# Linear attention on eight cores: block-diagonal values filled by DMA, the block of values copied by GpSimd, state matmuls issued after the up-projection

## The chip, the cores and the metric

The kernel runs on eight cores of one Trainium2 chip. Time is device microseconds of the slowest core; less is better. Every core runs the same program: the batch has four sequences of 512 tokens, a pair of cores works on one sequence, and the two cores of a pair differ only in which half of the tokens they write out at the end. Everything is fp32.

## The reference, cut to what matters

A block of pooled attention, a sign-weight layer, four transformer layers with causal linear attention, and a mixture of experts follow each other, each with a residual and a layer norm. The change lies in the four layers:

```python
for l in range(4):                       # x: [tokens, 128], 16 heads of 8
    q, k, v = x @ Wq[l] + bq[l], x @ Wk[l] + bk[l], x @ Wv[l] + bv[l]
    q, k = elu(q) + 1, elu(k) + 1
    # per head, causal, in chunks:
    #   state = sum over earlier chunks of k^T v          ("before")
    #   scores = tril(q k^T) inside the chunk             ("within")
    att = (q @ state + scores @ v) / (q . sum of k up to here + 1e-6)
    x = ln(x + att @ Wo[l] + bo[l])
    x = ln(x + gelu(x @ W1[l] + b1[l]) @ W2[l] + b2[l])
```

## The kernel before

A unit is one layer of one half sequence (T = 256 tokens, NT = 2 tiles of 128). There are UNITS = 8 of them, u = 0 to 7; unit u uses layer u // 2 and group u % 2. The chunk is C = 32 tokens, so a unit has NC = 8 chunks and a tile of 128 tokens has RT = 4 of them. Channels are written 32j + 8g + d (four j, four g, d in a head of 8), so a head is a pair (j, g).

The engines run five programs written by hand, joined by semaphores; each executes strictly in the order of its loop. Iteration u of the loop does the attention of unit u and, woven into it, the norm and the MLP of unit u - 1. On TensorE: projections of unit u (L396, L407, L401), fillers that keep it busy (`keep_clock`, L332), keys to tokens (L321), first norm of u - 1 to features (L492), state matmuls (L423), up-projection of u - 1 (`mlp_up`, L503), scores of chunks 0 to 3 (L435), denominators (L443), down-projection (`mlp_down`, L513), scores of chunks 4 to 7, attention to earlier chunks (`attend_before`, L464), denominators to features (L451), attention within the chunk (`attend_within`, L474), second norm to features (L522), output projection (L483). Unit 1 differs: its keys and queries are projected within iteration 0 and its first scores stand ahead of the norm.

The values of a unit reach SBUF as `v_tm` (tokens on partitions), written by VectorE (`bias_values`, L1004, semaphore `s_v`). Two rearranged forms are made of them:

- `v_blk`, where partitions 32r to 32r + 31 of each tile keep only chunk r. It is the moving operand of the state matmuls. ScalarE makes it with four copies (`block_values`, L774) between the exp of the queries (L759) and the copy of the keys (L768).
- `values_g`, where chunk n has a block for each g on partitions 32g to 32g + 31. It moves data between partition quarters: 16 copies for the pairs (r, g), by `spread_values` (L288). GpSimd makes the first eight (`spread_first_values`), VectorE the last eight (`spread_last_values`). It is the stationary operand of `attend_within`, with 32 adjacent columns for each j.

After `block_values` ScalarE copies the keys (L768), writes the first norm of u - 1 in features (`x1T`, L763), makes `queries_j` with four copies (L780), loads the table of GELU (L825), runs four GELUs (`hidden`, L785), loads the other table back (L829) and handles the denominators (L791, L797) and `xT` (L801). VectorE normalises (L891), makes kT and qT (L990 to L999), a running sum (L1017), three blocks of `keys_g` (L1011), then the prefix of the states (L1023 to L1030), its eight value copies, the masked scores (L1037) and the inverse denominators (L1050). GpSimd makes the reciprocal standard deviation (L1341, L1343), the residual of the first norm (L1323, L1326), the fourth block of `keys_g` (L1300), `qk_sum` (L1318) and its eight value copies. SyncE issues the loads and, at the end, the two stores; it waits in between.

The PSUM bank of the denominators is shared with the states, so `denominators` waits until VectorE has read the states (semaphore `s_kv`, L1023). `attend_before` takes its stationary operand with a step of eight elements, `attend_within` with adjacent ones:

```python
before = state[q, u % 2, :, n - 1] if n else state[q, (u - 1) % 2, :, NC - 1]      # attend_before
pe.matmul(o_ps[q, n * C:(n + 1) * C], before, qT[...], ...)
pe.matmul(o_ps[q, n * C:(n + 1) * C], values_g[:, u % 2, n, j, :, :], probs[...], ...)   # attend_within
```

Of the kernel before, what the change touches and what calls it, by code (L numbers as in the profile page):

```python
# [11 lines left out]
D = 128  # L12
# [9 lines left out]
C = 32  # L22
# [16 lines left out]
def build(nc, a, out):  # L39
# [6 lines left out]
    with ctx:  # L46
        def sb(name, shape, dt=f32):
            return ctx.enter_context(nc.sbuf_tensor(name, shape, dt))
# [60 lines left out]
        kT = sb("kT", [128, 2, T])  # L109
        keys_g = sb("keys_g", [128, 2, NC, 4, C])  # L110
        queries_j = sb("queries_j", [128, 2, NC, 4, C])
        values_g = sb("values_g", [128, 2, NC, 4, 4, HD])
        keys_tm = sb("keys_tm", [128, 2, NT, 128])
        v_tm = sb("v_tm", [128, 2, NT, 128])
        v_blk = sb("v_blk", [128, 2, NT, RT, 128])
# [99 lines left out]
        def over_tiles(row):  # L215
# [33 lines left out]
        s_qe, s_ke, s_qm, s_km, s_q, s_k, s_v, s_vb, s_vg, s_vd, s_kg, s_kp, s_qj, s_ktm = (  # L249
            sem(n) for n in ("s_qe", "s_ke", "s_qm", "s_km", "s_q", "s_k", "s_v", "s_vb", "s_vg", "s_vd", "s_kg",  # L250
                             "s_kp", "s_qj", "s_ktm"))
        s_kv, s_kc, s_st, s_ks, s_qk, s_p, s_den, s_inv, s_iw, s_iT, s_att = (
            sem(n) for n in ("s_kv", "s_kc", "s_st", "s_ks", "s_qk", "s_p", "s_den", "s_inv", "s_iw", "s_iT", "s_att"))
        s_y1, s_bn1, s_mv1, s_lv1, s_rs1, s_z1, s_x1T, s_h = (
# [26 lines left out]

        one_row = ones[:, 0:1].broadcast_to([128, T])

        def spread_values(eng, u, r, g):

            src = v_tm[C * r:C * r + C, u % 2].rearrange("p t (j g d) -> p t j g d", j=4, g=4)
            dst = values_g[C * g:C * g + C, u % 2].rearrange("p (t r) j g d -> p t r j g d", r=RT)
            return eng.tensor_copy(dst[:, :, r, :, g, :], src[:, :, :, g, :])  # L288

        @block.sync  # L290
        def _(sp):

            x_v = a["x"].rearrange("(g t p) d -> g p t d", p=128, t=NT)
            for g in range(G):
                sp.dma_start(x_in[:, g], x_v[g]).then_inc(ld_x[g], 16)
                if g == 0:
                    sp.dma_start(cols0[:, :], a["cols0"]).then_inc(ld_c0, 16)
                    sp.dma_start(w0[:, :, :], a["w0"].rearrange("n i o -> i n o")).then_inc(ld_w0, 16)
            sp.dma_start(cols_l[:, :, :], a["cols_l"].rearrange("l i n -> i l n")).then_inc(ld_a, 16)
            sp.dma_start(w_qkv[:, :, :, :], a["w_qkv"].rearrange("l n i o -> i l n o")).then_inc(ld_a, 16)  # L300
            sp.dma_start(rows_l[:, :, :, :], rows_of(a["rows_l"])).then_inc(ld_a, 16)
            sp.dma_start(rows0[:, :, :], rows_of(a["rows0"])).then_inc(ld_r0, 16)
            sp.dma_start(w_o[:, :, :], a["w_o"].rearrange("l i o -> i l o")).then_inc(ld_o, 16)
            sp.dma_start(w_1[:, :, :], a["w_1"].rearrange("l i f -> i l f")).then_inc(ld_1, 16)
            sp.dma_start(w_2[:, :, :, :], a["w_2"].rearrange("l (f p) d -> p l f d", p=128)).then_inc(ld_2, 16)
            sp.dma_start(half_col[:, :], rows_of(a["half"])).then_inc(ld_e, 16)
            sp.dma_start(gate_w[:, :], a["gate_w"]).then_inc(ld_e, 16)
            sp.dma_start(we_1[:, :, :], a["we_1"].rearrange("e i f -> i e f")).then_inc(ld_e, 16)
            sp.dma_start(we_2[:, :, :, :], a["we_2"].rearrange("e (f p) d -> p e f d", p=128)).then_inc(ld_e, 16)

            o_v = out.rearrange("(g p) d -> g p d", p=128)
            for g in range(G):
                sp.wait_ge(e_z, g + 1)
                sp.dma_start(o_v[g], result[:, g, :]).then_inc(st_out, 16)
            sp.wait_ge(st_out, 16 * G)

        @block.tensor
        def _(pe):
# [146 lines left out]
                                  start=(n == first), stop=False, skip_group_check=True)  # L465

            def attend_within(u):
                pe.wait_ge(s_vg, 8 * (u + 1))
                pe.wait_ge(s_vd, 8 * (u + 1))
                for n in range(NC):  # L470
                    pe.wait_ge(s_p, 2 * u + n // 4 + 1)
                    for j in range(4):
                        q = slice(32 * j, 32 * j + 32)
                        mm = pe.matmul(o_ps[q, n * C:(n + 1) * C], values_g[:, u % 2, n, j, :, :],  # L474
                                       probs[:, u % 2, n, q], start=False, stop=True, skip_group_check=True)
                mm.then_inc(pe_o, 1)

# [111 lines left out]
            for u in range(UNITS + 1):  # L589
                if u < UNITS:  # L590
                    if u != 1:
                        project_keys(u)
                    project_values(u)
                    if u != 1:
                        project_queries(u)
                        keep_clock(5)
                if u == 0:
                    ffn_to_tokens(1)
                if u < UNITS:
                    keys_to_tokens(u)  # L600
                if u == 1:
                    keep_clock(8)
                    scores(u, 0)
                if u == UNITS:
                    keep_clock(12)
                if u:
                    norm1_to_features(u - 1)
                if u == UNITS:
                    keep_clock(3)
                if u < UNITS:  # L610
                    states(u)
                if u == 0:
                    keep_clock(4)
                    norm_to_features(5, 0).then_inc(p_x2, 1)
                    keep_clock(0)
                if u:
                    mlp_up(u - 1, (0, 1))
                    mlp_up(u - 1, (2, 3))
                if u < UNITS:
                    if u != 1:  # L620
                        scores(u, 0)
                    denominators(u)
                if u:
                    mlp_down(u - 1, (0, 1))
                    if u == UNITS:
                        own_to_features(0)
                    mlp_down(u - 1, (2, 3))
                if u < UNITS:
                    scores(u, 1)
                    if u == 0:  # L630
                        project_keys(1)
                    attend_before(u)
                    spread_denominators(u)
                    attend_within(u)
                    if u == 0:
                        project_queries(1)
                    keep_clock(1)
                if u and u - 1 < UNITS - G:
                    norm2_to_features(u - 1)
                if u < UNITS:  # L640
                    output(u)
# [31 lines left out]
        def _(act):  # L673
# [96 lines left out]
            def block_values(u):  # L770
                act.wait_ge(s_v, u + 1)
                for r in range(RT):
                    q = slice(C * r, C * r + C)
                    act.activation(v_blk[q, u % 2, :, r, :], v_tm[q, u % 2], ACT.Copy).then_inc(s_vb, 1)  # L774

            def spread_queries(u, j):

                act.wait_ge(s_q, u + 1)
                q = slice(32 * j, 32 * j + 32)
                act.activation(queries_j[q, u % 2, :, j, :], qT[q, u % 2].rearrange("p (n c) -> p n c", c=C),  # L780
                               ACT.Copy).then_inc(s_qj, 1)
# [23 lines left out]
            for u in range(UNITS + 1):  # L805
# [3 lines left out]
                if u == 1:  # L809
                    for j in range(4):  # L810
                        spread_queries(u, j)
                if u < UNITS:
                    block_values(u)
                    keys_to_tokens(u)
                if u == 0:
                    rstd0(5)
# [63 lines left out]
        def _(dve):  # L880
# [160 lines left out]
            def spread_last_values(u):  # L1041
                for k in range(8):
                    spread_values(dve, u, 2 + k // 4, k % 4).then_inc(s_vd, 1)
# [75 lines left out]
            for u in range(UNITS + 1):  # L1119
# [21 lines left out]
                    norm0(5)  # L1141
                if u < UNITS:
                    prefix_states(u)
                    spread_last_values(u)
                    mask_scores(u, 0)
                    invert_denominators(u)
                if u:
# [100 lines left out]
        def _(pool):  # L1248
# [54 lines left out]
            def spread_first_values(u):  # L1303

                pool.wait_ge(s_v, u + 1)
                pool.wait_ge(s_kp, u + 1)
                pool.wait_ge(s_qk, u + 1)
                if u:
                    pool.wait_ge(s_r1, u)
                for k in range(8):  # L1310
                    if k:
                        pool.wait_ge(s_vg, 8 * u + k)
                    spread_values(pool, u, k // 4, k % 4).then_inc(s_vg, 1)

            def weigh_key_sums(u):
                pool.wait_ge(s_ks, u + 1)
# [38 lines left out]
            for u in range(UNITS):  # L1355
                if u == 1:
                    spread_last_keys(u)
                if u:
                    rstd1(u - 1)
                    residual1(u - 1)  # L1360
                if u != 1:
                    spread_last_keys(u)
                weigh_key_sums(u)
                spread_first_values(u)
                pool.wait_ge(s_vg, 8 * (u + 1))
                if u < G:
                    block_residual(u)
                    pool.tensor_tensor(x2b[:, u], x2[:, u], over_tiles(rows0[:, 2, :]), ALU.add).then_inc(s_x2b, 1)
# [91 lines left out]
```

## Time and profile before

| | before |
|---|---|
| median of 3 runs | 200.43 us (198.65 to 200.52) |
| span of the profiled execution, slowest core | 197.2 us |
| spans of the eight cores | 194.2 to 197.2 us |
| busy PE / DVE / ACT / POOL in that execution | 167.9 / 152.0 / 110.1 / 92.2 us |
| stretch from one `xT` of ScalarE to the next (102.57 to 117.51) | 14.94 us |

The profile is of one execution; its own time is its span, the profile gives no other. The median of the timed runs is 3.2 us above the span, which is what lies around the first and last instruction and the scatter of runs. PE is TensorE, PEld its weight loads, DVE VectorE, ACT ScalarE, POOL GpSimd, SP SyncE. Times in the timelines are microseconds from the span's start. Instructions of fp32 matmuls come in pairs, so 32 matmuls are x64.

### The profile page before, as it was taken

Reading aid. Unit: us, or ns where it says so; the run is one execution under the profiler, and the core shown is the slowest. Engines: PE = TensorE matmul, PEld = TensorE weight load, DVE = VectorE, ACT = ScalarE, POOL = GpSimd, SP = SyncE. Lnnn points to the kernel's source line nnn. Section 1 sums busy time; section 2 is a strip of 40 time slices with the busy share of each in tenths; the row PEclk is TensorE's granted clock in tenths of the full one; section 3 lists DMA queues with packets and bytes.
Section 4 is the critical chain, followed back from the end, with each engine's and each line's share of the span. In section 5 each row is a group of like instructions: output and inputs, shape, how many; then the busy total and the mean of one; then the engine's idle time right before and its main releaser. Section 6 shows DMA issues by size and latency. Waiting matters only on the chain.

```text
span 197.2 us, 5427 instructions; the slowest of 8 cores (194.2 to 197.2 us)
## 1 busy us (share of the span) xinstructions
PE 167.9 (85%) x2142; PEld 148.1 (75%) x2142; DVE 152.0 (77%) x474; ACT 110.1 (56%) x229; POOL 92.2 (47%) x205
## 2 busy tenths in 40 slices
PE   6464389698998898898898898898899999999992
PEld 6242257587986886886886886886888899999891
DVE  2587837977779969969969969969979473899962
ACT  3363246337928928928938937937923446543240
POOL 7981401814866546546546546746616434100032
PEclk9998557979999999999999999999999999999968
DMA  3998999900000000000000000000000000000000
GB/s 79 249 265 248 299 277 338 261 9 0 3 3 0 0 5 3 0 3 0 3 3 0 0 3 5 3 3 0 3 3 0 3 2 0 3 0 0 3 0 27
DMA packets 7849, 10.40 MB, mean 53 GB/s; under 512 B 1168, under 2 KB 4624, under 8 KB 7696
## 3 DMA queue, kind: packets, MB, share of 16 engines
q1 hardware_dynamic: 7824, 10.06, 17.8%
q8 instruction: 17, 0.28, 0.6%
q14 instruction: 8, 0.07, 0.1%
HBM read 9.93 MB, written 0.13 MB: 51 GB/s over the span
## 4 chain that ended last, share of the span: by engine, by line
PE 40%; ACT 25%; DVE 24%; issue 3%; POOL 3%; DMA 2%; SPq 1%; POOLq 0%; DVEq 0%
PE bank L513 8%; ACT v_blk L774 6%; ACT queries_j L780 6%; PE bank L435 5%; PE bank L464 4%; ACT L825 4%; DVE q_exp L1189 4%; DVE top_half L1186 3%; PE bank L396 3%; PE bank L474 3%; ACT hidden L785 3%; DVE bn L883 2%; DMA x_in<-in_x 2%; PE bank L332 2%; POOL rs L1343 2%
## 5 line engine op out<-in xcount | busy, mean ns | idle before, releaser
L332 PE MATMUL bank<-ident 128*128 128x128 f32 x172 | 26.7, 300 | 1.5 <-POOL ident L1254 1.5
L332 PEld LDWEIGHTS bank<-ident 128*128 128x128 f32 x172 | 24.5, 211 | 2.6 <-POOL ident L1254 1.5
L1341 POOL TENSOR_TENSOR lv<-mv,ln_eps 128x2 f32<-128x2 f32 x20 | 4.0, 198 | 36.4 <-DVE mv L886 36.4
L288 POOL COPY values_g<-v_tm 32x64 f32<-32x64 f32 x64 | 17.2, 268 | 5.1 <-POOL qk_sum L1318 1.7
L513 PE MATMUL bank<-w,hidden 128*128 128x128 f32 x128 | 16.6, 281 | 3.3 <-ACT hidden L785 3.3
L435 PE MATMUL bank<-queries_j,keys_g 128*128 128x128 f32 x128 | 17.9, 285 | 0.7 <-ACT xT L723 0.6
L513 PEld LDWEIGHTS bank<-w,hidden 128*128 128x128 f32 x128 | 15.0, 192 | 4.3 <-ACT hidden L785 4.3
L562 PE MATMUL bank<-we,hidden 128*128 128x128 f32 x128 | 18.1, 290 | 0.0
L435 PEld LDWEIGHTS bank<-queries_j,keys_g 128*128 128x128 f32 x128 | 16.5, 198 | 1.6 <-issue 1.1
L862 ACT ACTIVATE hidden<-bank 128x512 f32<-128x512 f32 x16 | 9.5, 597 | 14.0 <-PE bank L555 14.0
L555 PE MATMUL bank<-ownT,we 128*128 128x128 f32 x128 | 16.7, 276 | 0.0
L562 PEld LDWEIGHTS bank<-we,hidden 128*128 128x128 f32 x128 | 16.6, 204 | 0.0
L288 DVE COPY values_g<-v_tm 32x64 f32<-32x64 f32 x64 | 14.5, 227 | 2.0
L503 PE MATMUL bank<-x1T,w 128*128 128x256 f32 x64 | 15.9, 392 | 0.0
L555 PEld LDWEIGHTS bank<-ownT,we 128*128 128x128 f32 x128 | 15.4, 192 | 0.0
L1343 POOL TENSOR_TENSOR rs<-lv,minus_half 128x2 f32<-128x2 f32 x20 | 14.1, 703 | 1.6
L1011 DVE TENSOR_SCALAR keys_g<-kT,same_g 128x256 f32<-128x256 f32 x24 | 14.0, 638 | 0.0
L780 ACT ACTIVATE queries_j<-qT 32x256 f32<-32x256 f32 x32 | 13.1, 410 | 1.5 <-DVE qT L999 0.9
L503 PEld LDWEIGHTS bank<-x1T,w 128*128 128x128 f32 x64 | 11.5, 189 | 3.0 <-ACT x1T L763 1.5
L774 ACT ACTIVATE v_blk<-v_tm 32x256 f32<-32x256 f32 x32 | 13.1, 410 | 0.6
L785 ACT ACTIVATE hidden<-bank,cols_l 128x256 f32<-128x256 f32 x32 | 12.7, 474 | 0.1
L891 DVE TENSOR_SCALAR z<-y,mv,rs 128x128 f32<-128x128 f32 x28 | 8.4, 342 | 4.2 <-POOL rs L1343 4.2
(196 smaller groups left out, 381.7 us busy)
## 6 DMA issues: line engine op xcount, KB each, us to landing
we<-in_we SPq DMA_DIRECT2D x1, 2048.0 KB, 9.2
rows_l<-in_rows_l SPq DMA_DIRECT2D x1, 1792.0 KB, 14.3
w<-in_w SPq DMA_DIRECT2D x1, 1024.0 KB, 15.8
w_qkv<-in_w_qkv SPq DMA_DIRECT2D x1, 768.0 KB, 8.4
x_in<-in_x SPq DMA_DIRECT2D x2, 128.0 KB, 3.6
w<-in_w SPq DMA_DIRECT2D x1, 256.0 KB, 4.6
w_o<-in_w_o SPq DMA_DIRECT2D x1, 256.0 KB, 13.8
rows<-in_rows SPq DMA_DIRECT2D x1, 192.0 KB, 12.1
```

The source lines that it names most:

```text
L288: return eng.tensor_copy(dst[:, :, r, :, g, :], src[:, :, :, g, :])
L332: pe.matmul(banks[bank][:, 0:128], ident[:, :], ident[:, :], start=True, stop=True)
L435: mm = pe.matmul(s_ps[i][:, k * 128:(k + 1) * 128], keys_g[:, u % 2, n, :, :], queries_j[:, u % 2, n, :, :], start=True, stop=True)
L503: mm = pe.matmul(h_ps[f], w_1[:, layer(u), f * 128:(f + 1) * 128], x1T[:, u % 2], start=True, stop=True)
L513: mm = pe.matmul(y2_ps[:, t * 128:(t + 1) * 128], hidden[:, u % 2, f, t * 128:(t + 1) * 128], w_2[:, layer(u), f, :], start=(f == 0 and t ...
L555: mm = pe.matmul(u_ps[i % 3][:, f * 128:(f + 1) * 128], we_1[:, e, f * 128:(f + 1) * 128], ownT[:, g, :], start=True, stop=True)
L562: mm = pe.matmul(y_ps(i), h_e[:, i % 4, f * 128:(f + 1) * 128], we_2[:, i % E, f, :], start=(f == 0), stop=(f == NF - 1))
L774: act.activation(v_blk[q, u % 2, :, r, :], v_tm[q, u % 2], ACT.Copy).then_inc(s_vb, 1)
L780: act.activation(queries_j[q, u % 2, :, j, :], qT[q, u % 2].rearrange("p (n c) -> p n c", c=C), ACT.Copy).then_inc(s_qj, 1)
L785: act.activation(hidden[:, u % 2, f], h_ps[f], ACT.Gelu, bias=cols_l[:, layer(u), 6 + f:7 + f])\
L1011: dve.tensor_scalar(keys_g[:, u % 2, :, g, :], kT[:, u % 2].rearrange("p (n c) -> p n c", c=C), same_g[:, g:g + 1], None, ALU.mult).then_i ...
L1343: pool.tensor_tensor(rs, lv, minus_half[:, :], ALU.pow).then_inc(s_rs, 1)
```

## The change

The columns of Wv and of its bias are permuted on the host, so that `v_tm` holds channel 32j + 8g + d at position (8g + d) * 4 + j. The 32 values of one g are then adjacent, and `values_g` takes them as they are. For units 1 to 7 SyncE fills `values_g` with 16 DMAs of 32 partitions x 2 tiles x 32 values (128 bytes a run) as soon as `v_tm` is there; VectorE and GpSimd copy nothing for it. Unit 0 keeps its 16 copies. `attend_within` picks every fourth column. `v_blk` is made by GpSimd for units 1 to 7, right behind the reciprocal deviation of u - 1 and ahead of the residual, with a source step of four elements; ScalarE keeps it for unit 0. The residual of the first norm moves behind `qk_sum`. On TensorE the state matmuls of units 1 to 7 move from ahead of the up-projection to behind it.

```diff
-        values_g = sb("values_g", [128, 2, NC, 4, 4, HD])
+        values_g = sb("values_g", [128, 2, NC, 4, 4 * HD])
+        s_vq = [sem(f"s_vq{p}") for p in range(2)]
+        def block_of(u, r):
+            return v_blk[C * r:C * r + C, u % 2, :, r, :].rearrange("p t (j m) -> p t j m", j=4)
+        def values_of(u, r):
+            return v_tm[C * r:C * r + C, u % 2].rearrange("p t (m j) -> p t j m", j=4)
+        def spread_blocks(u, r, g):
+            src = v_tm[C * r:C * r + C, u % 2, :, 4 * HD * g:4 * HD * (g + 1)]
+            dst = values_g[C * g:C * g + C, u % 2].rearrange("p (t r) g m -> p t r g m", r=RT)
+            return dst[:, :, r, g, :], src
+        def move_values(sp, u):
+            sp.wait_ge(s_v, u + 1)
+            for r in range(RT):
+                for g in range(4):
+                    dst, src = spread_blocks(u, r, g)
+                    sp.dma_start(dst, src).then_inc(s_vq[u % 2], 16)
...
+            for u in range(1, UNITS):
+                move_values(sp, u)
...
             def attend_within(u):
-                pe.wait_ge(s_vg, 8 * (u + 1))
-                pe.wait_ge(s_vd, 8 * (u + 1))
+                if u:
+                    pe.wait_ge(s_vq[u % 2], 16 * 4 * RT * ((u + 1) // 2))
+                else:
+                    pe.wait_ge(s_vg, 8)
+                    pe.wait_ge(s_vd, 8)
...
-                        mm = pe.matmul(o_ps[q, n * C:(n + 1) * C], values_g[:, u % 2, n, j, :, :],
+                        mine = values_g[:, u % 2, n].rearrange("p g m -> p (g m)")[:, j::4]
+                        mm = pe.matmul(o_ps[q, n * C:(n + 1) * C], mine,
...
-                if u < UNITS:
+                if u == 0:
                     states(u)
...
                     mlp_up(u - 1, (2, 3))
+                if 1 <= u < UNITS:
+                    states(u)
...
+                if u == 0:
+                    block_values(u)
                 if u < UNITS:
-                    block_values(u)
                     keys_to_tokens(u)
...
-                    spread_last_values(u)
+                    if u == 0:
+                        spread_last_values(u)
...
+            def block_values(u):
+                pool.wait_ge(s_v, u + 1)
+                pool.wait_ge(s_rs1, u)
+                for r in range(RT):
+                    if r:
+                        pool.wait_ge(s_vb, RT * u + r)
+                    pool.tensor_copy(block_of(u, r), values_of(u, r)).then_inc(s_vb, 1)
...
                     rstd1(u - 1)
-                    residual1(u - 1)
+                    block_values(u)
+                    pool.wait_ge(s_vb, RT * (u + 1))
                 if u != 1:
                     spread_last_keys(u)
                 weigh_key_sums(u)
-                spread_first_values(u)
-                pool.wait_ge(s_vg, 8 * (u + 1))
+                if u:
+                    residual1(u - 1)
+                else:
+                    spread_first_values(u)
+                    pool.wait_ge(s_vg, 8)
...
-        "w_qkv": np.stack([at["Wq"], at["Wk"], at["Wv"]], axis=1),
+        "w_qkv": np.stack([at["Wq"], at["Wk"], at["Wv"][:, :, by_g]], axis=1),
```

## Rows read from the trace of the kernel before

**Rows 1.** The page: granted clock of TensorE in 40 slices, in tenths

```profile
PEclk9998557979999999999999999999999999999968
```

**Rows 2.** Chain of work that ended last, one unit: start us, us, what

```profile
102.57 0.57 ACT xT L801
...
105.27 0.30 ACT v_blk L774
...
106.91 0.38 ACT keys_tm L768
...
107.32 0.56 ACT x1T L763
...
109.52 1.28 ACT L825
...
111.71 2.05 PE bank L513 x16
...
114.65 1.12 PE bank L464 x64
...
116.14 0.69 PE bank L474 x50
```

**Rows 3.** Timeline of PE, same unit: start us, us, line, what, count [idle before]

```profile
105.94 0.49 PE L492 MATMUL bank<-ident,z 128*128 128x128 f32 x2
107.35 0.65 PE L423 MATMUL bank<-v_blk,keys_tm 128*32 128x128 f32 x16 [0.92 <-ACT keys_tm L768]
107.94 1.99 PE L503 MATMUL bank<-x1T,w 128*128 128x256 f32 x8
109.77 1.05 PE L435 MATMUL bank<-queries_j,keys_g 128*128 128x128 f32 x8
```

**Rows 4.** Timeline of DVE, same unit

```profile
104.37 0.42 DVE L1004 TENSOR_TENSOR v_tm<-bank,rows_l 128x256 f32<-128x256 f32 x1
...
105.45 0.59 DVE L891 TENSOR_SCALAR z<-y,mv,rs 128x128 f32<-128x128 f32 x2
107.34 1.97 DVE L1011 TENSOR_SCALAR keys_g<-kT,same_g 128x256 f32<-128x256 f32 x3
110.77 1.87 DVE L288 COPY values_g<-v_tm 32x64 f32<-32x64 f32 x8
```

**Rows 5.** Timelines of PE and DVE, unit 1, and a step of its chain

```profile
48.17 0.38 PE L492 MATMUL bank<-ident,z 128*128 128x128 f32 x2
...
49.99 0.42 DVE L1023 TENSOR_TENSOR kv<-bank,same_g_wide 128x256 f32<-128x256 f32 x1 [1.24 <-PE bank L423]
...
52.28 1.88 PE bank L513 x16
```

**Rows 6.** GpSimd by shape: busy us, mean ns of one

```profile
L1300 POOL TENSOR_SCALAR keys_g<-kT,same_g 128x256 f32<-128x256 f32 x8 | 4.1, 519 | 12.7 <-DVE kT L992 12.7
...
L1276 POOL COPY same_g_wide<-same_g 128x256 f32<-128x256 f32 x1 | 0.4, 396 | 0.1
```

**Rows 7.** Timelines of DVE and POOL near 8 us

```profile
8.21 0.91 DVE L891 TENSOR_SCALAR z<-x_in,mv,rs 128x128 f32<-128x128 f32 x2 [0.60 <-ACT rs L679]
...
8.02 0.95 POOL L1281 MEMSET v_blk<- 128x1024 f32 x1
```

**Rows 8.** One line's instructions, 75 to 120 us: duration ns min/median/max

```profile
L464 PEld LDWEIGHTS bank<-qT,state x184: 131/153/156, 84.8 to 115.5; 32*32 32x32 f32 x184
...
L474 PEld LDWEIGHTS bank<-probs,values_g x192: 106/109/113, 86.3 to 116.6; 128*32 128x32 f32 x192
```

**Rows 9.** DMA issues: timeline of SP, then KB and us from issue to landing

```profile
23.54 0.43 SPq L307 DMA_DIRECT2D gate_w<-in_gate_w  x1
24.02 0.43 SPq L308 DMA_DIRECT2D we<-in_we  x1
...
out<-y_b SPq DMA_DIRECT2D x2, 64.0 KB, 1.5
...
cols<-in_cols SPq DMA_DIRECT2D x1, 3.5 KB, 3.1
```

More of the change, by code:

```diff
@@ L282, in build @@
         one_row = ones[:, 0:1].broadcast_to([128, T])
-        def spread_values(eng, u, r, g):
-            src = v_tm[C * r:C * r + C, u % 2].rearrange("p t (j g d) -> p t j g d", j=4, g=4)
-            dst = values_g[C * g:C * g + C, u % 2].rearrange("p (t r) j g d -> p t r j g d", r=RT)
-            return eng.tensor_copy(dst[:, :, r, :, g, :], src[:, :, :, g, :])
+        def block_of(u, r):
[6 more added lines that the diff above has]
+            return dst[:, :, r, g, :], src
+        def spread_values(eng, u, r, g):
+            dst, src = spread_blocks(u, r, g)
+            return eng.tensor_copy(dst, src)
+        def move_values(sp, u):
+            sp.wait_ge(s_v, u + 1)
+            for r in range(RT):
+                for g in range(4):
+                    dst, src = spread_blocks(u, r, g)
+                    sp.dma_start(dst, src).then_inc(s_vq[u % 2], 16)
         @block.sync
@@ L609, in _ @@
                     keep_clock(3)
-                if u < UNITS:
+                if u == 0:
                     states(u)
-                if u == 0:
                     keep_clock(4)
@@ L773, in block_values @@
                     q = slice(C * r, C * r + C)
-                    act.activation(v_blk[q, u % 2, :, r, :], v_tm[q, u % 2], ACT.Copy).then_inc(s_vb, 1)
+                    act.activation(block_of(u, r), values_of(u, r), ACT.Copy).then_inc(s_vb, 1)
             def spread_queries(u, j):
@@ L1305, in spread_first_values @@
                 pool.wait_ge(s_v, u + 1)
[L1306 to L1309, printed above, removed]
                 for k in range(8):
                     if k:
-                        pool.wait_ge(s_vg, 8 * u + k)
+                        pool.wait_ge(s_vg, k)
                     spread_values(pool, u, k // 4, k % 4).then_inc(s_vg, 1)
+            def block_values(u):
[5 more added lines that the diff above has]
+                    pool.tensor_copy(block_of(u, r), values_of(u, r)).then_inc(s_vb, 1)
             def weigh_key_sums(u):
@@ L1427 @@
     b1 = at["b1"].reshape(L, NF, 128).transpose(0, 2, 1)
+    by_g = np.arange(D).reshape(4, 4 * HD).transpose(1, 0).reshape(D)
     no_bias = np.zeros_like(at["bo"][:1])
@@ L1433 @@
         "rows0": np.stack([at["bo"][0], at["gf"], at["bef"]]),
-        "w_qkv": np.stack([at["Wq"], at["Wk"], at["Wv"]], axis=1),
+        "w_qkv": np.stack([at["Wq"], at["Wk"], at["Wv"][:, :, by_g]], axis=1),
         "cols_l": np.concatenate([np.stack([at[n] for n in ("bq", "bk", "g1", "be1", "g2", "be2")], axis=2), b1],
                                  axis=2),
-        "rows_l": np.stack([at["bv"], at["g1"], at["be1"], at["b2"], at["g2"], at["be2"],
+        "rows_l": np.stack([at["bv"][:, by_g], at["g1"], at["be1"], at["b2"], at["g2"], at["be2"],
                             np.concatenate([at["bo"][1:], no_bias])], axis=1),
```

## The prediction

> **What bounds the kernel now.** I read the page first. TensorE's granted clock is at its upper level, 2.4 GHz, in all middle slices [rows 1]; so nothing there is to be had from the clock, and a saved microsecond is worth one. Then I read the chain of waits over one unit [rows 2]. A unit is a closed loop of 14.94 us from `xT` to `xT`. After the exp of the queries the chain lies on ScalarE: four copies of `v_blk` from 105.27, the copy of the keys at 106.91, `x1T` at 107.32, four copies of `queries_j`, the table load at 109.52 and two GELUs. At 111.71 it passes to TensorE with the down-projection and stays there (scores, `attend_before`, `attend_within`) to the next `xT`. The eight value copies of VectorE and of GpSimd are in no link of it: VectorE makes its eight from 110.77 to 112.64 [rows 4], while ScalarE has its GELUs and TensorE the down-projection. So two things matter: how far ScalarE's chain moves up without its four copies, and what the changed TensorE instructions cost.
>
> **ScalarE's copies.** Without them the keys could be copied at once, but `x1T` waits for its transposes, which end at 105.94 + 0.49 = 106.43 [rows 3]. With a wake-up of some 0.1 us `x1T` starts at 106.54, where it started at 107.32 [rows 2]: the chain gains 0.78 us a unit, not the 1.64 us from 105.27 to 106.91. Everything behind, up to `attend_within`, moves up by as much if nothing new is late.
>
> **State matmuls behind the up-projection.** The up-projection needs 109.77 - 107.94 = 1.83 us [rows 3]. It starts at 107.16 instead of 107.94 and ends at 108.99; the states add 0.65 us at most [rows 3], so the scores can start at 109.5 to 109.65, before at 109.77. They also need VectorE's `keys_g`, done at 107.34 + 1.97 = 109.31 [rows 4]. The scores of eight instructions take 0.9 to 1.05 us [rows 3], so the denominators stand at 110.5 or later; VectorE's read of the states (0.42 [rows 5]) is over by then, and the down-projection can follow at 110.93, when the GELUs allow it. The move costs nothing in units 2 to 7, its cover being the scores. In unit 1 the scores are already done, and the cover is gone: `x1T` cannot start before 48.17 + 0.38 = 48.55 [rows 5] plus 0.1; 0.56 for it, 1.83 for the up-projection, 0.65 for the states, 0.5 for VectorE's read and 0.35 for the denominators lead to 52.5, and the down-projection started at 52.28 [rows 5]. I take a loss of 0.2 us in unit 1.
>
> **GpSimd's copies of the block of values.** A copy of 32 x 256 is not in the trace. Lower bound 0.40 us (copy of 128 x 256 from a broadcast source), upper bound 0.75 us (half over the 128 x 256 tensor-scalar of 0.52 us) [rows 6]; a step of four elements at the source speaks against the lower end. I take 0.52, with 0.05 between two, 2.3 us for the four. They follow the reciprocal deviation, which releases VectorE's z at 105.45 [rows 4], and end at 107.8; the states want them at 108.99. Queued behind them are the fourth block of `keys_g`, `qk_sum` and the residual; they end near 108.3, 109.1 and 110.9, ahead of the scores, the denominators and VectorE's second residual sum (113.0). So their own length is hidden, with 1 us of cover.
> What is not hidden is that they run beside VectorE's z. The trace has such a pair [rows 7]: z at 8.21 beside a memset of GpSimd that ran from 8.02 to 8.97; two z took 0.91 us, ending 0.15 us after the memset, where two alone take 0.59 [rows 4]. `keys_g` beside GpSimd takes 1.97 us for three. Now z and the first copy start together. If VectorE comes first, z loses nothing; if GpSimd does, z ends one copy later at most, about +0.3 us. I take +0.15, which leaves 0.63 us a unit.
> The page "Advanced Engine Details and Errata" of the Trainium skill, section "SBUF Cachelines", says that SBUF reads come in lines of 16 bytes and that an access pattern needs two hits on a line to hide the latency; a step of four fp32 has one. The trace has no GpSimd copy with such a step; by that rule the copies lie nearer their upper bound.
>
> **`attend_within` with every fourth column.** Its instructions take 0.69 us of the chain; the 64 of `attend_before`, whose stationary operand has a step of eight elements, take 1.12 us [rows 2]. One weight load is 109 ns against 153 ns [rows 8], both of 32 columns. The two differ in rows used too (128 against 32), so the step need not be the cause: the cost is between 0 and 0.43 us a unit. I take 0.43, because the surplus is in the load, which more columns explain and more rows don't, and no other row is nearer. It falls on the chain in all eight units: attention and the next `xT` both stand behind it. The skill's rule of two hits, quoted above, fits that load: by it the step of four pays as the step of eight does.
>
> **The DMAs.** SyncE waits for `v_tm`, ready at 104.37 + 0.42 = 104.8 [rows 4], then issues 16. An issue holds its queue 0.43 us and the next starts 0.48 us after it [rows 9]. The last starts at 104.85 + 15 x 0.48 = 112.05. From issue to landing a store of this kernel takes 1.5 us, a small load from memory 3.1 us [rows 9]; both bound it: 113.6 to 115.2. TensorE will want them at 116.14 - 0.63 = 115.5. They are hidden, at the upper bound by 0.3 us. No queue but SyncE's is passed, and SyncE has nothing else to do until the end.
>
> **VectorE and GpSimd without 16 value copies.** VectorE's 1.87 us [rows 4] and GpSimd's eight copies go, off the chain: nothing, since the inverse denominators then wait for nothing later than ScalarE's table loads, and the second residual sum for the down-projection. The permutation costs no instruction. Unit 0 keeps its copies.
>
> **Sum.** Units 2 to 7: 6 x 0.63 = 3.8 us gained. Unit 1: 0.2 lost. `attend_within`: 8 x 0.43 = 3.4 lost. Net gain 0.2 us: a span of 197.0 instead of 197.2. Around the profiled span lie 3.2 us to the median of 200.43; they stay. Forecast 200.2 us.
>
> **The rivals.**
> - *The step costs nothing* on the weight loads. For it: 32 rows against 128 is a real difference between the rows. Against it: it is the load that is longer. Then the gain is 3.8 - 0.2 = 3.6, with z first 4.5: 196.8 us.
> - *GpSimd's copies hold VectorE up* (the other side: slower). The place is VectorE from z to the third block of `keys_g`. If a copy takes 0.75 us, z waits for the first, ready at 106.4, the minimum of the queries for the second (from 107.0), and qT, which ScalarE's `queries_j` need at 107.1, comes at 107.6. The sum of keys and `keys_g` follow beside the rest and GpSimd's `qk_sum` comes at 110.2, and the down-projection at 111.6, 0.1 before its old start. Gain 6 x 0.1 - 0.2 - 3.4 = -3.0: 203.4 us. It decides from about 0.65 us a copy, where qT passes 107.1 by more than z's delay. For it: the pair of [rows 7] and the 1.97 us of [rows 4]; against it: 0.52 us for a larger tensor-scalar.
> - *The DMAs are late.* With 0.56 us from issue to issue and 3.1 to land, the last is there at 104.85 + 8.4 + 3.1 = 116.35, 0.85 us after 115.5, in seven units: 200.2 + 6 = 206 us. Breaking even is near 0.5 us at the slow landing. Against it: the landing of 3.1 was one from memory.
> - *Freeing ScalarE frees nothing.* It would take z later by 0.78; that is the second rival's mechanism and counted there.
>
> **How the numbers follow.** Chances: forecast 0.42 (own range 198.6 to 202.2, from the halves of z's delay and of the step's cost), free step 0.30, contention 0.16, late DMAs 0.12. The range is 196.4 to 203.8: below lie the luckiest of the free step (0.06), above most of the late DMAs and the worst of the contention (0.13). A change of under 1%, 2 us, is about what a measurement of this kernel cannot tell from none. Faster by more: nearly all of the free step and 0.04 of the forecast, 0.31. Slower by more: 0.14 of the contention, 0.10 of the DMAs and 0.04 of the forecast, 0.28. Within 1%: 0.41.
>
> **What would show it.** ScalarE: `x1T` starts within 0.15 us of the end of its transposes, and the stretch from `xT` to the first GELU is 0.5 to 0.8 us shorter. VectorE: two z take 0.6 to 0.9 us. TensorE: weight loads of `attend_within` near 150 ns and its 64 instructions in 1.1 us; at 109 ns and 0.69 us the first rival holds. GpSimd: four copies in 2.1 to 2.6 us. SyncE: sixteen issues in under 8 us, and no idle time of TensorE ahead of `attend_within`. The forecast is wrong if TensorE waits there, or if the down-projection waits for the denominators instead of the GELUs.

## The result, and the profile after

| | before | after |
|---|---|---|
| median, 5 runs each | 200.43 us | 216.4 us |
| ratio of the undisturbed runs | | 1.07, 95% interval 1.062 to 1.078 |
| spans of the eight cores in the profiled execution | 194.2 to 197.2 us | 205.2 to 214.7 us |
| busy DVE / ACT, slowest core | 152.0 / 110.1 us | 145.2 / 100.3 us |

The change makes the kernel slower by 7%. I forecast no change, with a range up to 203.8 us. In the five runs some executions had one half of the chip at a lower clock; the ratio leaves those out, and the two that remain are 213.0 and 214.8 us. The page is of core 6, the slowest; the timelines below are of core 0.

From the page after, the granted clock, the chain by engine, and the costliest issue:

```profile
PEclk9757559999999969996996999999999999999978
...
DVE 28%; SPq 28%; PE 24%; DMA 9%; issue 5%; POOL 3%; ACT 2%; POOLq 0%; DVEq 0%; ACTq 0%
...
values_g<-v_tm SPq DMA_DIRECT2D x112, 8.0 KB, 1.8
```

ScalarE, which held 25% of the chain before, holds 2% of it. SyncE's queue and the DMAs hold 37%. And the clock, which in [rows 1] stood at 9 throughout the middle, falls in several slices. The chain of waits of core 0 from the ninth issue of a unit on (start us, us, what); the first issue of that unit starts at 92.39:

```profile
97.49 0.60 SPq L309
98.08 0.43 issue
98.51 0.59 SPq L309
99.10 0.05 issue
99.15 0.68 SPq L309
99.83 0.05 issue
99.88 1.62 SPq L309
...
102.82 0.60 SPq L309
103.43 0.04 issue
103.47 1.77 DMA values_g<-v_tm
105.24 0.04 issue
105.29 1.20 PE bank L502 x59
...
110.08 0.44 DVE v_tm L1034
110.51 0.02 issue
110.53 0.58 SPq L309
```

An issue takes 0.60 us and the next starts 0.64 us after it; the rows of the loads had 0.43 and 0.48 [rows 9]. Single ones take longer, here 1.62 us. The sixteenth starts at 103.47 and has landed 1.77 us after its start, and only then does `attend_within` start. The unit is now a loop of its own: values, sixteen issues, landing, `attend_within`, output projection, the next unit's projections, values. Three timelines of core 0 show what TensorE, VectorE and GpSimd do (last column: idle time before it):

```profile
105.29 1.21 PE L502 MATMUL bank<-probs,values_g 128*32 128x32 f32 x64 [1.45 <-DMA values_g<-v_tm]
106.42 0.80 PE L356 MATMUL bank<-ident 128*128 128x128 f32 x2
...
107.44 1.06 PE L511 MATMUL bank<-w_o,attT 128*128 128x128 f32 x4
108.30 1.22 PE L420 MATMUL bank<-xT,w_qkv 128*128 128x256 f32 x2
```

```profile
111.14 1.16 DVE L921 TENSOR_SCALAR z<-y,mv,rs 128x128 f32<-128x128 f32 x2
```

```profile
110.88 2.11 POOL L1349 COPY v_blk<-v_tm 32x256 f32<-32x256 f32 x3
```

TensorE stands idle for 1.45 us, and what follows runs slowly. Busy time by stretch on the same core (columns: stretch, its length, busy time of PE, PEld, DVE, ACT, POOL, then the granted clock, DMA share and GB/s):

```profile
105.30:106.50 1.20, 1.20 (x65) 1.14 (x65) 0.00 (x0) 0.00 (x0) 0.74 (x1) 0.85 0.05 14
106.50:109.80 3.30, 3.30 (x14) 3.02 (x15) 1.55 (x6) 0.81 (x2) 0.02 (x1) 0.54 0.00 0
110.00:113.00 3.00, 2.39 (x17) 1.79 (x15) 2.85 (x8) 1.18 (x4) 2.69 (x4) 1.00 0.04 6
```

The granted clock falls to 0.54 of full, which is mostly the lower level of 1.2 GHz, right after the wait: the output projection takes 1.06 us there, 0.71 before. The length of the wait alone does not decide it. On core 0 the clock falls behind the waits of 1.45 and 1.35 us and not behind those of 1.30 and 1.67 us; on core 6 it falls three times, behind 1.36, 2.79 and 2.21 us. The four cores on which it never falls within the layers (1, 2, 3 and 5) have spans of 205.2 to 206.5 us, the four on which it does 207.6 to 214.7, and the slowest core decides. In the run of 213.0 us, too, the longest core (211.3 us) has the lowest mean clock, 0.925, and the shortest (202.8 us) has 0.964. TensorE's waits for these DMAs add up to between 3.3 us (core 3) and 8.2 us (core 6).

The weight loads of `attend_within`, against [rows 8] (duration ns min/median/max):

```profile
L502 PEld LDWEIGHTS bank<-probs,values_g x512: 134/157/168, 38.5 to 158.1; 128*32 128x32 f32 x171
```

### The profile page after: what moved, and what is told of

Same layout as the page of the kernel before. It is cut to its first block, busy times and chain, and to the rows that moved or that the text cites. A ratio compares the mean times of both kernels' runs of the same rounds, so it can differ in the third digit from the quotient of the medians.

```text
span 214.7 us, 5418 instructions; the slowest of 8 cores (205.2 to 214.7 us)
## 1 busy us (share of the span) xinstructions
PE 178.6 (83%) x2142; PEld 155.7 (73%) x2142; DVE 145.2 (68%) x418; ACT 100.3 (47%) x201; POOL 97.4 (45%) x177
## 4 chain that ended last, share of the span: by engine, by line
DVE 28%; SPq 28%; PE 24%; DMA 9%; issue 5%; POOL 3%; ACT 2%; POOLq 0%; DVEq 0%; ACTq 0%
SPq L309 27%; DMA values_g<-v_tm 7%; PE bank L502 5%; DVE bn L913 4%; DVE q_exp L1220 3%; DVE top_half L1217 3%; PE bank L511 2%; PE bank L356 2%; POOL rs L1379 2%; DMA x_in<-in_x 2%; PE bank L590 2%; DVE mv L916 2%; PE bank L345 2%; DVE y L1091 1%; PE bank L541 1%
## 5 line engine op out<-in xcount | busy, mean ns | idle before, releaser
L356 PE MATMUL bank<-ident 128*128 128x128 f32 x172 | 28.3, 312 | 1.5 <-POOL ident L1285 1.5
L356 PEld LDWEIGHTS bank<-ident 128*128 128x128 f32 x172 | 25.9, 221 | 2.7 <-POOL ident L1285 1.5
L1349 POOL COPY v_blk<-v_tm 32x256 f32<-32x256 f32 x28 | 21.1, 753 | 2.2
L531 PE MATMUL bank<-x1T,w 128*128 128x256 f32 x64 | 15.9, 392 | 4.7 <-ACT x1T L792 4.7
L459 PEld LDWEIGHTS bank<-queries_j,keys_g 128*128 128x128 f32 x128 | 15.5, 191 | 2.3 <-issue 2.3
L921 DVE TENSOR_SCALAR z<-y,mv,rs 128x128 f32<-128x128 f32 x28 | 14.1, 544 | 4.3 <-POOL rs L1379 3.9
L502 PE MATMUL bank<-probs,values_g 128*32 128x32 f32 x512 | 9.8, 232 | 8.6 <-DMA values_g<-v_tm 8.2
L531 PEld LDWEIGHTS bank<-x1T,w 128*128 128x128 f32 x64 | 11.5, 189 | 7.4 <-ACT x1T L792 5.3
L502 PEld LDWEIGHTS bank<-probs,values_g 128*32 128x32 f32 x512 | 8.7, 156 | 10.5 <-DMA values_g<-v_tm 9.8
L1379 POOL TENSOR_TENSOR rs<-lv,minus_half 128x2 f32<-128x2 f32 x20 | 14.6, 729 | 1.6
L1085 DVE TENSOR_TENSOR attT<-bank,inv_T 128x256 f32<-128x256 f32 x8 | 3.4, 425 | 13.9 <-PE bank L502 13.9
```

Source lines behind the costliest of these rows:

```text
L356: pe.matmul(banks[bank][:, 0:128], ident[:, :], ident[:, :], start=True, stop=True)
L459: mm = pe.matmul(s_ps[i][:, k * 128:(k + 1) * 128], keys_g[:, u % 2, n, :, :], queries_j[:, u % 2, n, :, :], start=True, stop=True)
L502: mm = pe.matmul(o_ps[q, n * C:(n + 1) * C], mine, probs[:, u % 2, n, q], start=False, stop=True, skip_group_check=True)
L531: mm = pe.matmul(h_ps[f], w_1[:, layer(u), f * 128:(f + 1) * 128], x1T[:, u % 2], start=True, stop=True)
L921: dve.tensor_scalar(dst[:, t, :], src[:, t, :], mv[:, t, 0:1], rs[:, t:t + 1], ALU.subtract, ALU.mult).then_inc(s_z, 1)
L1349: pool.tensor_copy(block_of(u, r), values_of(u, r)).then_inc(s_vb, 1)
```

## The experiments

**Fewer DMAs.** The changed kernel with the DMAs of the last, the last two or the last three r left out (for three: `range(1)`):

```diff
-            for r in range(RT):
+            for r in range(1):
...
-                    pe.wait_ge(s_vq[u % 2], 16 * 4 * RT * ((u + 1) // 2))
+                    pe.wait_ge(s_vq[u % 2], 16 * 4 * ((u + 1) // 2))
```

> The changed kernel with only the four DMAs of r = 0 in units 1 to 7; the other twelve are left out, so values_g is wrong there. Theory 1: as eight DMAs within 1 us, 201 to 204 us, since both are in time; this is what the rest of the change is worth by itself. Rival (cost by number of DMAs): 3 us below the run with eight.

> The changed kernel with the twelve DMAs of r = 0 to 2 in units 1 to 7; the four of r = 3 are left out, so values_g is wrong there. Theory, lateness: 12 x 0.64 + 1.8 = 9.5 us from the values to the last landing, and TensorE wants them some 11.5 us after them in the run with four DMAs: in time, 205 us as with four. Rival, each DMA costs by itself (112 DMAs more than none, 84 between sixteen and four a unit, 8.8 us): about 211 us.

> The same with eight DMAs (r = 0, 1), the other eight left out and not copied by any engine. Lateness: 205 us. Cost by number: 208 us. Against the earlier run with eight DMAs and VectorE's eight copies (209.8 us) it also gives the price of those copies behind the late states: 4 to 5 us if that was theirs.

| DMAs a unit | 16 | 12 | 8 | 4 |
|---|---|---|---|---|
| median us | 213.0, 214.8 | 206.3 | 206.3 | 205.1 |
| ratio to before (interval) | 1.070 (1.062 to 1.078) | 1.032 (1.026 to 1.038) | 1.032 (1.028 to 1.036) | 1.029 (1.023 to 1.034) |

Twelve cost what eight cost, and with four it is the same within the intervals; only the last four matter. So the DMAs cost by being late, not by their number: about 4% or 8 us. The count bears it out. With four DMAs the values are ready at 109.46 and TensorE starts `attend_within` at 120.98, 11.5 us later, without a wait. The time to landing counts from the start of an issue, so sixteen regular ones need 15 x 0.64 + 1.8 = 11.4 us, twelve 8.8. (The expectations that say 12.0 and 9.5 us count one pitch too many.) Sixteen just fit, with no cover at all: on core 3, in the unit whose issues start at 127.5, all are regular, the last landing comes 11.2 us after the values, and TensorE doesn't wait. It waits where something is irregular. In the unit shown, the first and the last issue are 11.1 us apart and not 9.6, 1.5 us more by three longer steps, and the wait is 1.45. In unit 2 of core 0 (59.4 to 69.0) all issues are regular, but one DMA lands only 3.1 us after its issue starts, and the wait is 1.30. Twelve have the same irregular ones, with issues up to 2.6 us and landings up to 4.1, and 2.6 us of cover for them: no wait. Issues and landings with sixteen and with four (the last line of each: from issue to landing, us):

```profile
L309 SPq DMA_DIRECT2D values_g<-v_tm x112: 585/597/1623, 43.1 to 155.4; - x112
...
DMA to landing us min/median/max: 1.7/1.8/3.3
```

```profile
L309 SPq DMA_DIRECT2D values_g<-v_tm x28: 585/586/734, 47.4 to 142.5; - x28
...
DMA to landing us min/median/max: 1.8/1.8/2.2
```

What makes single issues long and single landings late was not tried. With sixteen they come to the waits of 3.3 to 8.2 us a core and to the clock that falls behind some of them; with twelve, eight or four there is neither within the layers. The runs of this table compute wrong values from unit 1 on, since the copies that are left out are made by nobody; only their time is read.

**The DMAs undone, wholly or by half.** Wholly, cut to what matters; by half, `move_values` keeps r = 0, 1 and VectorE makes its eight copies in every unit:

```diff
-            for u in range(1, UNITS):
-                move_values(sp, u)
...
-                    if u == 0:
-                        spread_last_values(u)
+                    spread_last_values(u)
...
-                else:
-                    spread_first_values(u)
-                    pool.wait_ge(s_vg, 8)
+                spread_first_values(u)
+                pool.wait_ge(s_vg, 8 * (u + 1))
```

> The changed kernel with its 16 DMAs a unit undone: eight copies on VectorE behind the prefix of the states, eight on GpSimd behind the residual. Layout, step of four in attend_within, block of values on GpSimd and order of the state matmuls stay. Theory 1, the sixteen DMA issues are what is late (0.64 us from issue to issue, 16 of them and 1.8 us to land make 12.0 us, where the kernel leaves 10.7): the wait of TensorE ahead of attend_within (5 to 8 us in all) and its knock-on go, and 201 to 205 us is left, a little over before, for the step and for z beside GpSimd. Rival, the loss is GpSimd's copies and the step: 210 us or more stay.

> The changed kernel with eight DMAs a unit (r = 0, 1) and VectorE's eight copies for r = 2, 3 again. Theory 1: 8 x 0.64 + 1.8 = 6.9 us from the values to the last landing, long before attend_within; TensorE does not wait there, 201 to 205 us. Rival (the DMAs cost by being in flight, not by being late, half of them half of it): about 207 us.

Measured: 209.9 us (ratio 1.052, 1.049 to 1.056) and 209.8 us (1.050, 1.046 to 1.054). Both lie above what I expected, and no DMA is late in either. The chain of the run with eight DMAs shows where it went:

```profile
116.16 0.62 PE bank L447 x16
116.77 0.02 issue
116.80 0.44 DVE kv L1053
...
117.95 0.69 DVE state L1060
118.65 0.03 issue
118.68 0.18 DVE values_g L301
...
120.43 0.69 DVE probs L1067
121.12 0.11 DVE den L1078
```

VectorE reads the states, which now come late, and then makes its eight copies; the denominators wait behind them. ScalarE waits for the inverse denominators 17.3 us in all, against 5.7 with eight DMAs and no copies. Against that run (206.3 us, ratio 1.032) the copies cost 1.8%, 3.5 us.

**States behind the up-projection, alone.** On the kernel before:

```diff
-                if u < UNITS:
-                    states(u)
                 if u == 0:
+                    states(u)
                     keep_clock(4)
...
                     mlp_up(u - 1, (2, 3))
+                if 1 <= u < UNITS:
+                    states(u)
```

> The kernel before with the state matmuls of units 1 to 7 behind the up-projection, nothing else. My forecast said the move costs nothing, but with the first runs in hand: VectorE reads the states only then, still has its eight value copies behind them, and the inverse denominators and the second residual sum come later. Theory: 0.4 to 1 us a unit, 203 to 206 us. Rival, as forecast: 200.4 us or, since the up-projection no longer waits for the states' inputs, a little less.

Measured: 206.7 us, ratio 1.032 (1.029 to 1.036). VectorE waits for the states, and ScalarE waits for VectorE's inverse denominators, 15.1 us in all, where the same waits of the kernel before add up to 5.5 us. The late sum on VectorE, and the waits of ScalarE (us in all, count, us of the longest):

```profile
115.75 0.42 DVE L1024 TENSOR_TENSOR kv<-bank,same_g_wide 128x256 f32<-128x256 f32 x1 [1.12 <-PE bank L423]
```

```profile
ACT inv_wide L792 <- DVE inv_den L1051: 15.1, 8, 4.1
```

**The step alone.** On the kernel before: the values permuted, the same copies by the same engines, and

```diff
-                        mm = pe.matmul(..., values_g[:, u % 2, n, j, :, :], ...)
+                        mine = values_g[:, u % 2, n].rearrange("p g m -> p (g m)")[:, j::4]
+                        mm = pe.matmul(..., mine, ...)
...
-                    act.activation(v_blk[q, ...], v_tm[q, u % 2], ACT.Copy)
+                    act.activation(v_blk[q, ...], v_tm[q, u % 2].rearrange("p t (m j) -> p t j m", j=4), ACT.Copy)
```

> The kernel before with one part of the change alone: values permuted, attend_within takes every fourth column, copies by the same engines at the same places. My forecast's term: weight loads of 153 ns for 109, 0.43 us a unit in eight units, 203.9 us. Rival (the step is free): 200.4 us and 109 ns.

Measured: 214.0 us, ratio 1.071 (1.066 to 1.075), four times the surcharge I expected. The loads came to 157 ns as foretold, but ScalarE reads with the step too:

```profile
L775 ACT ACTIVATE v_blk<-v_tm 32x256 f32<-32x256 f32 x32 | 21.2, 661 | 0.6
L782 ACT ACTIVATE queries_j<-qT 32x256 f32<-32x256 f32 x32 | 13.1, 410 | 1.5 <-DVE qT L1001 0.9
```

Four such copies a unit are 1.0 us longer, and on the chain. With 0.43 us for `attend_within` that is 11.4 us over eight units, of 14.7 measured. TensorE meanwhile idles 1.78 us ahead of the states, where it idled 0.92 [rows 3], and its clock falls in one or more units of every core. On the slowest core the up-projection behind that wait takes 23.0 us in all, where the kernel before has 15.9 (its line, then this run's):

```profile
L503 PE MATMUL bank<-x1T,w 128*128 128x256 f32 x64 | 15.9, 392 | 0.0
```

```profile
L504 PE MATMUL bank<-x1T,w 128*128 128x256 f32 x64 | 23.0, 523 | 0.0
```

That the clock is the whole rest is my reading; no run separates it. A wait of such length need not bring it down: in the run with the states moved alone, core 7 waits 1.37 us ahead of its up-projections and its clock stays up through units 2 to 7.

**Adjacent columns.** The run with four DMAs, with `[:, 32 * j:32 * j + 32]` for `[:, j::4]`; the columns are then the wrong ones, and only the time is read.

> The run with four DMAs (twelve of sixteen left out), and attend_within takes 32 adjacent columns instead of every fourth, so both values_g and its use are wrong; only the access of TensorE's weight load changes against that run (205.1 us). Theory, the step is the cause of the longer loads: back to 109 ns a load and 0.69 us a unit, 3.4 us less, 201.7 us. Rival, the surplus comes from something else in attend_within: 205 us.

Measured: 200.7 us, ratio 1.003 (1.000 to 1.007), and the load is back:

```profile
L502 PEld LDWEIGHTS bank<-probs,values_g x512: 106/109/113, 41.4 to 147.5; 128*32 128x32 f32 x171
```

Each run goes by its own runs of the kernel before (199.3 and 200.4 us), so the ratios compare better than the medians: 1.029 less 1.003 is 2.6%, 5 us (4.4 by the medians), of which 8 x 0.43 = 3.4 are the loads themselves; where the other 1 to 1.6 us lie is open. The rival "The step costs nothing" is ruled out.

**The copies behind z.** The run with four DMAs, and in GpSimd's `block_values`

```diff
-                pool.wait_ge(s_rs1, u)
+                pool.wait_ge(s_z1, NT * u)
```

> The run with four DMAs, and GpSimd waits for VectorE's z of the first norm before its four copies of the block of values. Theory, each z waits for a whole GpSimd copy of 0.75 us: two z take 0.6 us instead of 1.5, x1T comes 0.8 us earlier in a unit; the copies (3.2 us) now end near the end of the up-projection and hand back some of it: 201 to 203 us against 205.1. Rival, z is slow for another reason: z stays at 1.5 us and the time at 205 us or above.

Measured: 201.8 us, ratio 1.006 (1.003 to 1.009), 2.3% or 4.5 us less than with four DMAs alone (3.3 us by the medians). VectorE and GpSimd in the run with four DMAs:

```profile
110.25 1.49 DVE L921 TENSOR_SCALAR z<-y,mv,rs 128x128 f32<-128x128 f32 x2
...
110.35 3.22 POOL L1349 COPY v_blk<-v_tm 32x256 f32<-32x256 f32 x4
```

and with the copies behind z:

```profile
108.05 0.60 DVE L921 TENSOR_SCALAR z<-y,mv,rs 128x128 f32<-128x128 f32 x2
...
108.78 3.08 POOL L1349 COPY v_blk<-v_tm 32x256 f32<-32x256 f32 x4 [0.77 <-DVE z L921]
...
112.00 0.64 PE L447 MATMUL bank<-v_blk,keys_tm 128*32 128x128 f32 x16 [0.32 <-POOL v_blk L1349]
```

Two z take 1.49 us beside the copies and 0.60 without. Each ends with a copy: the first two copies run from 110.35 to 110.98 and from 111.04 to 111.66, the two z from 110.25 to 111.06 and from 110.99 to 111.75. The price of the new place is 0.32 us of TensorE waiting for the last copy. In seven units 0.89 less 0.32 is 4.0 us.

**A version that beats both.** From the kernel before, with neither permutation nor DMA. ScalarE's copies of r = 0, 1 stay, in the time in which it would wait for the transposed keys; r = 2, 3 go to GpSimd behind z, and its residual behind `qk_sum`; the states go behind the up-projection; and four of VectorE's eight value copies go to ScalarE behind its second table load. Cut:

```diff
-                for r in range(RT):
+                for r in range(RT if u == 0 else 2):
...
+            def spread_few_values(u):
+                for g in range(4):
+                    act.activation(dst[:, :, 3, :, g, :], src[:, :, :, g, :], ACT.Copy).then_inc(s_va, 1)
...
-                for k in range(8):
+                for k in range(8 if u == 0 else 4):
...
+            def block_values(u):
+                pool.wait_ge(s_v, u + 1)
+                pool.wait_ge(s_z1, NT * u)
+                for r in (2, 3):
+                    pool.tensor_copy(v_blk[q, u % 2, :, r, :], v_tm[q, u % 2]).then_inc(s_vbp, 1)
```

> From the kernel before, without the permutation and without DMAs: ScalarE keeps the first two copies of the block of values, which fit the time in which it waits for the transposed keys; GpSimd makes the other two behind z; states behind the up-projection; VectorE keeps four value copies, ScalarE makes four behind its second table load, GpSimd its eight behind the residual. Theory: no step, no z beside a copy, nothing on VectorE late, so the 0.78 us of ScalarE's chain that I forecast are had in six units: 195 to 198 us. Rival: ScalarE's four copies or VectorE's order make the denominators late and 200 us stays.

Measured: 196.2 us, ratio 0.978 (0.972 to 0.985), so 1.5 to 2.8% faster than before. ACT, DVE, POOL and PE in one unit:

```profile
104.12 0.84 ACT L780 ACTIVATE v_blk<-v_tm 32x256 f32<-32x256 f32 x2
105.08 0.38 ACT L774 ACTIVATE keys_tm<-bank 128x256 f32<-128x256 f32 x1
105.49 0.56 ACT L769 ACTIVATE x1T<-bank,cols_l 128x256 f32<-128x256 f32 x1
...
104.40 0.59 DVE L905 TENSOR_SCALAR z<-y,mv,rs 128x128 f32<-128x128 f32 x2
...
105.13 0.85 POOL L1333 COPY v_blk<-v_tm 32x256 f32<-32x256 f32 x2 [0.80 <-DVE z L905]
...
104.88 0.49 PE L497 MATMUL bank<-ident,z 128*128 128x128 f32 x2
```

`x1T` starts 0.12 us after the transposes end (104.88 + 0.49 = 105.37), z takes 0.59 us, and a GpSimd copy without the step is 0.42 us. From one copy of the keys to the next, 105.08 to 119.31, are 14.23 us; before the unit had 14.94. In six units that is 4.3 us, and 4.2 were measured.

> The version with split copies (196.2 us), with four fillers of TensorE instead of five ahead of the transposed keys. The chain of that version runs through the fillers, and kT is there 0.3 us before they end: up to 0.2 us a unit, 195 to 196 us. Rival: ScalarE's two copies end only 0.1 us before the keys come, so nothing is gained, and with TensorE idle longer its clock may fall: 196.2 us or more.

The edit is `keep_clock(4)` for `keep_clock(5)` behind the projection of the queries. Measured: 195.7 us, ratio 0.979 (0.974 to 0.983); no difference from the version above. The 0.2 us a unit that I expected at most would be under 1%, less than these intervals can tell.

## Why the prediction was wrong

**What held.** The chain lay on ScalarE and TensorE, and freeing ScalarE's copies is worth what was worked out from the end of the transposes, not the 1.64 us of the copies: the version with split copies had 0.71 us a unit of the 0.78. The step was the cause of the longer load: 153 ns were assumed from `attend_before`, 157 measured, 1.1 us a unit. The section "SBUF Cachelines" of the page "Advanced Engine Details and Errata" of the Trainium skill, with its two hits to a line of 16 bytes, agrees with that, and with ScalarE's 661 against 410 ns and GpSimd's 753 against 418.

**The step that failed: the DMAs.** "An issue holds its queue 0.43 us and the next starts 0.48 us after it" was taken from loads from memory; the moves within the core's memory took 0.60 and 0.64. The usual landing, 1.8 us, lay inside the bounds; the latest, 3.3 us on core 0, above them. So a regular chain took 15 x 0.64 + 1.8 = 11.4 us, where the sum had 8.8 to 10.4 and a use 10.7 us after the values. The use itself came only 11.4 to 11.5 us after them, because the rest of the change gained nothing. That left the regular chain just in time and without cover, and each long issue or late landing became a wait of TensorE. "They are hidden" was wrong by 3.3 to 8.2 us of waiting a core, and the lateness costs the 8 us between four DMAs and sixteen. TensorE's wait there is one of the two signs that the prediction names for being wrong. The rival "The DMAs are late" was the right mechanism at 0.12, by the pitch. It took every DMA of a unit to be regular, and it lacked the fallen clock, which I priced at nothing, since no saved time could come from it: a clock that is already at its upper level can still be lost.

**The step that failed next: z beside GpSimd.** I took 0.52 us a copy and a loss of 0.15 us, as if only one of the two could meet. A copy took 0.75 us on the average, the upper bound, and each z ended only with one: 1.49 us for two in most units, 0.9 more than alone. With four DMAs `x1T` starts 4.93 us after `xT` (107.24 to 112.17), before 4.75 (102.57 to 107.32): nothing of the 0.78 us was left, and that run without the step stands at 200.7 us, as before. This is the second rival by its cause and its point of decision (0.65 us a copy), but not by its path. It had z wait for one copy and the loss run through qT and `queries_j`; in the run with four DMAs both z wait, and the chain runs from z to `x1T` and the up-projection, while qT is done before `queries_j` start. So its price of 203.4 us lies near the 205.1 of that run in part by luck. The page "SBUF — State Buffer" of the Trainium skill, section "Who interferes with whom", says that GpSimd's ports are VectorE's second pair, and that where an instruction of VectorE uses that pair too, the one issued first keeps it for its whole length while the other is blocked. The 1.49 us against 0.60 agree with it; no run here shows the ports themselves.

**Two zeros that held only together.** "The move costs nothing" and "VectorE without its copies: nothing" each fail where the other is missing. The move by itself, with the copies kept, costs 6.3 us, and VectorE's copies behind the moved states 3.5 us. With both changes, in the run with four DMAs, ScalarE's waits for the inverse denominators add up to 5.8 us, as the 5.5 before: no cost is seen, and the sum was not hurt. But I named the scores as the cover of the move, and the cover is that VectorE's copies are gone.

**The sum again.** The forecast of 200.2 us held 3.4 for the step (4.4 to 5 measured, 1 to 1.6 more) and a gain of 3.8 on ScalarE that didn't come; that makes 205 to 205.6, beside the 205.1 of the run with four DMAs. The lateness of the sixteen, 8 us, adds the rest to the 213.0 and 214.8 measured.

## What to carry to other kernels

A chain of small DMAs has a latency of its own: their number less one, times the pitch from issue to issue, plus the landing of the last. Compare it with the time from the data to their use, take the pitch from a transfer of the same kind, and keep some cover, since single issues and landings here came 1 to 2 us late: twelve DMAs with 2.6 us to spare cost nothing more than four, sixteen with none cost 8 us. When work is moved to GpSimd, look which instruction of VectorE runs beside it and whether that one is on the chain: here two short ones went from 0.60 to 1.49 us. A layout that makes one move cheap makes every reader pay for the step, on each engine that reads it.

## What the runs showed of the hardware

- A DMA of 8 KB within the core's memory, in runs of 128 bytes: 0.60 us of SyncE's queue, 0.64 from start to start, landed 1.8 us after the start of its issue. With sixteen in a row single issues took up to 1.8 us and single landings up to 3.8, with twelve 2.6 and 4.1; with four or eight no issue took over 0.75 us and no landing over 2.3. The cause is open.
- A step of four fp32 at the source: ScalarE 32 x 256 661 ns for 410, GpSimd 753 for 418, a weight load of 32 columns 157 for 109.
- Of TensorE's waits for the DMAs, eight of 1.31 to 2.79 us were followed by the lower clock, and others, up to 1.67 us, were not. With four DMAs TensorE's waits within the layers stay under 0.8 us, and the clock stays up.
